# An FFN layer on one core: another order of loads, rounding passes and tail, and part of the rounding of weight tile 1 on GpSimd

**Profiler page.** How to read it: one execution, slowest core, us unless ns; L and a number is a source line. 1 busy time by engine, 2 the same in 40 slices (tenths; PEclk the granted TensorE clock), 3 DMA queues, 4 the chain that set the end, 5 groups by cost and what they waited for, 6 DMA issues and landing times.

```text
span 50.2 us, 667 instructions
## 1 busy us (share of the span) xinstructions
PE 43.2 (86%) x199; PEld 32.5 (65%) x199; DVE 39.8 (79%) x73; ACT 26.9 (54%) x45; POOL 7.8 (16%) x17
## 2 busy tenths in 40 slices
PE   2995799999999999499999999999999989997000
PEld 1330497978786886287787887887878849963000
DVE  2739898699999889999998799999476497976500
ACT  0953429977790591973609669270837548680000
POOL 3039704003991000000000000000000000008100
PEclk9999999999999999999999999999999999999965
DMA  0599999999940000000000000000000000410393
GB/s 0 124 313 320 331 353 400 416 411 417 411 196 0 0 0 0 0 13 0 0 0 0 0 7 0 0 0 0 0 0 0 0 0 0 149 67 0 121 385 121
DMA packets 2435, 5.71 MB, mean 114 GB/s; under 512 B 384, under 2 KB 640, under 8 KB 2432
## 3 DMA queue, kind: packets, MB, share of 16 engines
q1 hardware_dynamic: 2144, 5.40, 29.5%
q10 hardware_dynamic: 288, 0.28, 1.6%
HBM read 4.63 MB, written 1.05 MB: 113 GB/s over the span
## 4 chain that ended last, share of the span: by engine, by line
PE 46%; DVE 28%; ACT 9%; DMA 5%; issue 4%; DVEq 1%
PE gu L539 26%; PE acc L547 17%; DVE fuse L430 6%; DMA const_in<-in_consts_dram 5%; DVE w_in L354 4%; DVE w_q L360 4%; DVE h_lo L411 4%; DVE f_lo L438 4%; ACT w_big L229 3%; DVE gu L398 3%; PE acc L512 2%; ACT f_hi L271 2%; DVE res L443 1%; DVE w_big L348 1%; DVEq L71 1%
## 5 line engine op out<-in xcount | busy, mean ns | idle before, releaser
L539 PE MATMUL gu<-h_hi,w_q 128*128 128x512 f32 (+1 forms) x52 | 15.3, 382 | 0.8 <-DVE w_q L360 0.7
L539 PE MATMUL gu<-h_lo,w_q 128*128 128x512 f32 (+1 forms) x52 | 15.1, 377 | 0.0
L271 ACT CAST f_hi<-fuse 128x512 fp32r<-128x512 f32 (+1 forms) x13 | 7.7, 589 | 12.5 <-DVE fuse L430 12.5
L539 PEld LDWEIGHTS gu<-h_hi,w_q 128*128 128x128 f32 x52 | 9.3, 188 | 3.5 <-issue 1.1
L438 DVE TENSOR_TENSOR f_lo<-fuse,f_hi 128x512 fp32r<-128x512 f32 (+1 forms) x13 | 9.0, 689 | 2.7 <-ACT f_hi L271 1.8
L539 PEld LDWEIGHTS gu<-h_lo,w_q 128*128 128x128 f32 x52 | 9.5, 188 | 2.0
L430 DVE SCALAR_TENSOR_TENSOR fuse<-gu,const_in,silu 128x512 f32<-128x512 f32 (+1 forms) x13 | 9.2, 706 | 0.5 <-issue 0.3
L264 ACT ACTIVATE silu<-gu,const_in 128x512 f32<-128x512 f32 (+1 forms) x13 | 8.4, 648 | 0.8 <-PE gu L539 0.8
L547 PE MATMUL acc<-f_hi,w_q 128*128 128x512 f32 (+1 forms) x25 | 8.1, 388 | 0.1
L547 PE MATMUL acc<-f_lo,w_q 128*128 128x512 f32 (+1 forms) x25 | 8.1, 391 | 0.0
L354 DVE TENSOR_TENSOR w_in<-w_in,w_big 128x768 f32<-128x768 f32 (+2 forms) x7 | 5.8, 830 | 0.7 <-ACT w_big L229 0.6
(11 more groups left out here) (36 smaller groups left out, 23.3 us busy)
## 6 DMA issues: line engine op xcount, KB each, us to landing
w_in<-in_weights_dram SPq DMA_DIRECT2D x5, 384.0 KB, 7.0
x_sb<-in_x_dram SPq DMA_DIRECT2D x2, 512.0 KB, 4.8
x_tok<-in_x_by_time_dram SPq DMA_DIRECT2D x1, 1024.0 KB, 9.4
out_dram<-res SPq DMA_DIRECT2D x3, 256.0 KB, 2.4
w_in<-in_weights_dram SPq DMA_DIRECT2D x1, 256.0 KB, 4.4
out_dram<-res ACTq DMA_DIRECT2D x1, 256.0 KB, 2.6
const_in<-in_consts_dram SPq DMA_DIRECT2D x1, 151.0 KB, 2.3
w_in<-in_weights_dram SPq DMA_DIRECT2D x1, 128.0 KB, 6.1
```

The source lines that it names most:

```text
L271: nc.scalar.copy(f_hi[:, s % SLOTS, cols], fuse[:, s % SLOTS, cols]).then_inc(f_hi_made, 1)
L539: last = nc.tensor.matmul(gu[:, (s + q) % 2, part, cols], w_q[:, i, col:col + P], h[:, n, k, cols], start=(v == 0 and k == 0), stop=(v == ...
```

**Starting point.**

- median of 3 runs: 52.3 us (52.09 to 52.34)
- the profiled execution: 51.97 us
- its span, first to last instruction: 50.2 us
- mean granted TensorE clock: 0.98
- PE busy: 43.2 us (86%)
- DVE busy: 39.8 us (79%)
- ACT busy: 26.9 us (54%)
- POOL busy: 7.8 us (16%)

**Computes.**

```python
w = weights[subjects]; b = bias[subjects]             # (32, 32, 32), (32, 32)
h = einsum('bct,bcd->bdt', x, w) + b[:, :, None]      # x: (32, 32, 256)
def qmm(v, w, s):                                     # weights rounded to float8_e4m3
    return einsum('bsi,io->bso', v, w.astype(float8_e4m3fn).astype(v.dtype)) * s
out = x + qmm(silu(qmm(h, gate_w, gate_scale)) * qmm(h, up_w, up_scale), down_w, down_scale)
```

**Patch.**

- The loads: x is laid out so that each half comes in two parts of 128 time steps with 2 KB runs. Half 0 is one load still, half 1 two. Tile 1 is loaded in two parts as tile 0 is, its gate and up columns between the two parts of x's half 1; the down columns of tile 0 and tile 2 follow, and then the down columns of tile 1.
- One block copy of half 1 goes from ScalarE to VectorE.
- The rounding: the power of tile 1 is cut into gate/up and down. VectorE does power(1, gate/up) ahead of the sum of tile 0 and all four rest-of-h behind it; power(2) stands under step 0, the sum of tile 2 under step 1. ScalarE's big(1) is 512 columns wide and stands ahead of the h_hi of half 1.
- The down columns of tile 1 are rounded by GpSimd, as its third piece; VectorE's list has no such piece any more.
- The tail: gate_up(11) piece 0 stands ahead of down(9), piece 1 behind it, then down(10), and the down blocks of step 11 piece by piece, both output blocks of each. The finish of the last block is cut into two of 256 columns with a store each (from ScalarE and SyncE). ScalarE and GpSimd finish block 0 of half 0 in place of block 1, and VectorE block 1 in place of block 0. There are five stores.

```diff
-        BIGS = ((0, 0, GU), (1, 0, WCOL), (0, GU, WCOL)) + tuple((i, 0, WCOL) for i in range(2, IC))
-        DVE_PIECES = ((0, 0, GU), (0, GU, WCOL), (2, 0, WCOL), (1, GU, WCOL)) + tuple((i, 0, WCOL) for i in range(3, IC))
-        POOL_PIECES = ((1, 0, GU // 2), (1, GU // 2, GU))
-
-        ACT_BLOCKS = ((0, 1), (0, 1))
-        POOL_BLOCKS = ((), (2, 3))
-        DVE_BLOCKS = ((2, 3), ())
+        BIGS = ((0, 0, GU), (1, 0, GU), (0, GU, WCOL), (2, 0, WCOL), (1, GU, WCOL)) + tuple((i, 0, WCOL) for i in range(3, IC))
+        DVE_PIECES = ((0, 0, GU), (0, GU, WCOL), (2, 0, WCOL)) + tuple((i, 0, WCOL) for i in range(3, IC))
+        POOL_PIECES = ((1, 0, GU // 2), (1, GU // 2, GU), (1, GU, WCOL))
+
+        ACT_BLOCKS = ((0, 1), (0,))
+        POOL_BLOCKS = ((), (1, 2))
+        DVE_BLOCKS = ((2, 3), (3,))
...
             sp.dma_start(const_in[:], consts).then_inc(const_ld, 16)
+            sp.dma_start(x_sb[:, 0], x[0].rearrange("k p g t -> p k g t")).then_inc(x_ld[0][0], 16)
+            load_gate_up(0)
             load_x(0)
-            sp.dma_start(w_in[:, 0, 0:GU], weights[0, :, 0:GU]).then_inc(w_ld[0], 16)
+            load_gate_up(1)
             load_x(1)
-            load_w(1)
-            sp.dma_start(w_in[:, 0, GU:WCOL], weights[0, :, GU:WCOL]).then_inc(w_down_ld, 16)
-            for i in range(2, IC):
+            load_down(0)
+            load_w(2)
+            load_down(1)
+            for i in range(3, IC):
                 load_w(i)
...
             big(0)
             high_of_h(0, 1)
+            big(1)
             high_of_h(1, 0)
             high_of_h(1, 1)
-            big(1)
...
                 if s == 0:
+                    round_of(s)
                     big(2)
-                elif s == 3:
-                    big(4)
+                    continue
+                if s <= 3:
+                    big(s + 2)
+                elif s in (5, 6):
+                    big(s + 1)
                 round_of(s)
-                if s == 1:
-                    big(3)
-                elif s in (4, 5):
-                    big(s + 1)
-
+
+            s = STEPS - 1
+            silu_of(s, 0, PIECES[0])
+
+            act.wait_ge(y0_made, 1)
+            nc.scalar.activation(y_sc[:], acc[:, 0], ACT.Copy, scale=down_col[:, 0:1]).then_inc(y_scaled, 1)
+            silu_of(s, 1, PIECES[1])
...
             power(0, 0, GU)
-            rest_of_h(0, 0)
+            dve.wait_ge(tree_level[1], BITS)
+            for j in DVE_BLOCKS[1]:
+                nc.vector.tensor_copy(*block_of(1, j)).then_inc(cond_placed[1], 1)
+            power(1, 0, GU)
             add_big(0)
             take_big(0)
-            power(1)
-            rest_of_h(0, 1)
-            rest_of_h(1, 0)
-            rest_of_h(1, 1)
-            power(0, GU, WCOL)
+            for n in range(HALVES):
+                for k in range(KC):
+                    rest_of_h(n, k)
...
             for s in range(STEPS - 1):
                 fuse_of(s)
                 if s == 0:
-                    add_big(1)
+                    power(0, GU, WCOL)
+                    power(2)
                 elif s == 1:
-                    power(2)
+                    add_big(2)
                 elif s == 2:
-                    take_big(2)
                     power(3)
                 elif s == 3:
-                    add_big(4)
+                    add_big(3)
                 elif s == 4:
                     power(4)
                 elif s == 5:
+                    add_big(4)
+                elif s == 6:
                     add_big(5)
...
                 rest_of(s)
                 if s == 0:
+                    add_big(1)
                     take_big(1)
                 elif s == 1:
-                    add_big(2)
-                elif s == 2:
-                    add_big(3)
+                    power(1, GU, WCOL)
+                    take_big(2)
+                elif s == 3:
                     take_big(3)
-                elif s == 3:
-                    take_big(4)
                 elif s == 4:
                     power(5)
                 elif s == 5:
+                    take_big(4)
+                elif s == 6:
                     take_big(5)
-                elif s == 6:
-                    take_big(6)
-
+
+            s = STEPS - 1
+            fuse_of(s, 0, PIECES[0])
+            dve.wait_ge(x_tok_ld, 16)
+            dve.wait_ge(y0_made, 2)
+            finish(0, 1)
+            fuse_of(s, 1, PIECES[1])
             for q in range(LAST):
-                fuse_of(STEPS - 1, q, PIECES[q])
-            for q in range(LAST):
-                rest_of(STEPS - 1, q, PIECES[q])
-            for b in range(TB):
-                dve.wait_ge(y1_made, b + 1)
-                finish(1, b)
+                rest_of(s, q, PIECES[q])
+            dve.wait_ge(y1_made, 1)
+            finish(1, 0)
+            dve.wait_ge(y1_made, 2)
+            for cols in PIECES:
+                finish(1, 1, cols)
...
-            down_times(s - 2, 0).then_inc(y0_made, 1)
+            gate_up(s, 0, PIECES[0])
+            pe.wait_ge(f_hi_made, s - 1)
+            pe.wait_ge(f_lo_made, s - 1)
+            for b in range(TB):
+                down_block(s - 2, 0, b)
+                down_block(s - 2, 1, b).then_inc(y0_made, 1)
+            gate_up(s, 1, PIECES[1])
+            for v, part_made in enumerate((f_hi_made, f_lo_made)):
+                pe.wait_ge(part_made, s)
+                for b in range(TB):
+                    down_block(s - 1, v, b)
             for q in range(LAST):
-                gate_up(s, q, PIECES[q])
-            down_times(s - 2, 1).then_inc(y0_made, 1)
...
+                pe.wait_ge(f_hi_made, s + q + 1)
+                for b in range(TB):
+                    down_block(s, 0, b, PIECES[q])
+                pe.wait_ge(f_lo_made, s + q + 1)
+                for b in range(TB):
+                    last = down_block(s, 1, b, PIECES[q])
+                    if q == LAST - 1:
+                        last.then_inc(y1_made, 1)
```

More of the change, by code:

```diff
@@ L25, in adaln_ffn @@
 ):
-    _, _, GH, T = x.shape
+    HALVES, KC, _, GH, _ = x.shape
     C = D = 32
@@ L31, in adaln_ffn @@
     G = B // J
-    KC = T // P
+    T = KC * P
     IC = weights.shape[0]
-    HALVES = 2
     TOK = B * D // HALVES
@@ L79, in sem @@
             return ctx.enter_context(nc.semaphore(name))
-        x_sb = sb("x_sb", [P, G, T])
+        x_sb = sb("x_sb", [P, HALVES, KC, GH, P])
         subj_i = sb("subj_i", [P, G + B], I32)
@@ L124, in adaln_ffn @@
         x_tok_ld = sem("x_tok_ld")
-        x_ld = [sem(f"x_ld{n}") for n in range(HALVES)]
+        x_ld = [[sem("x_ld0")], [sem(f"x_ld1_{k}") for k in range(KC)]]
         w_ld = [sem(f"w_ld{i}") for i in range(IC)]
-        w_down_ld = sem("w_down_ld")
+        w_down_ld = [sem(f"w_down_ld{i}") for i in range(2)]
         warm_set = sem("warm_set")
@@ L194, in _, with load_x, load_gate_up, load_down @@
         def _(sp):
-            def load_x(n):
-                sp.dma_start(x_sb[:, n * GH:(n + 1) * GH], x[n]).then_inc(x_ld[n], 16)
+            def load_x(k):
+                sp.dma_start(x_sb[:, 1, k], x[1, k]).then_inc(x_ld[1][k], 16)
+            def load_gate_up(i):
+                sp.dma_start(w_in[:, i, 0:GU], weights[i, :, 0:GU]).then_inc(w_ld[i], 16)
+            def load_down(i):
+                sp.dma_start(w_in[:, i, GU:WCOL], weights[i, :, GU:WCOL]).then_inc(w_down_ld[i], 16)
             def load_w(i):
@@ L214, in _ @@
             sp.wait_ge(res_dve, 1)
+            store(1, 0, TOK)
+            sp.wait_ge(res_pool, 1)
             store(0, 0, TOK)
@@ L217, in _ @@
             store(0, TOK, 2 * TOK)
-            sp.wait_ge(res_dve, 3)
-            store(1, TOK, 2 * TOK)
-            sp.wait_ge(stored, 16 * 4)
+            sp.wait_ge(res_dve, 4)
+            store(1, TOK + TOK // 2, 2 * TOK)
+            sp.wait_ge(stored, 16 * 5)
         @block.scalar
@@ L341, in _ @@
             pool.wait_ge(y_scaled, 1)
-            nc.gpsimd.tensor_tensor(res[:, 1, 0], y_sc[:], x_tok[:, 1, 0], ALU.add).then_inc(res_pool, 1)
+            nc.gpsimd.tensor_tensor(res[:, 0, 0], y_sc[:], x_tok[:, 0, 0], ALU.add).then_inc(res_pool, 1)
         @block.vector
@@ L346, in power @@
             def power(i, lo=0, hi=WCOL):
-                dve.wait_ge(w_down_ld if i == 0 and lo == GU else w_ld[i], 16)
+                dve.wait_ge(w_down_ld[i] if lo == GU else w_ld[i], 16)
                 nc.vector.tensor_scalar(w_big[:, i, lo:hi].bitcast(U32), w_in[:, i, lo:hi].bitcast(U32), EXPONENT,
@@ L440, in rest_of, with finish @@
                                         ALU.subtract).then_inc(f_lo_made, 1)
-            def finish(n, b):
-                nc.vector.scalar_tensor_tensor(res[:, b, n], acc[:, TB * n + b], down_col[:, b:b + 1],
-                                               x_tok[:, b, n], ALU.mult, ALU.add).then_inc(res_dve, 1)
+            def finish(n, b, cols=slice(0, TOK)):
```

(13 more changed lines are left out.)

25 lines of the change are left out of this document (6 added, 19 removed).

**Effect.** The kernel now needs 4.0% less time.

The changed kernel takes 49.99 us in the median (49.97 to 50.52), the kernel before 52.2 (52.09 to 52.34); the ratio is 0.960 (95% interval 0.954 to 0.966).

What follows compares the result with a forecast made beforehand. TensorE was taken to bound the middle (21 to 38 us), leaving its start, its stall and the tail to gain. Terms summed to -1.46: 50.5 us profiled, 50.8 median after adding 0.33; forecast range 50.4 to 51.2, with rivals 50.3 to 51.5.

Steps and rivals of the forecast that it cites:

- first gate matmul: Start: with one ScalarE block copy fewer and an earlier power of tile 1, TensorE starts at 10.30, not 10.61: -0.31.
- stall before tile 2: TensorE's idle time before tile 2 goes entirely, as power(2) moves under step 0: -0.90.
- wait on f_lo(9), TensorE's tail: Tail: down(9) no longer waits for f_lo(9), -0.30; TensorE's new block order removes other waits, -0.20.
- last matmul's end to last finish's end: Tail: one finish of 0.71 and two of 256 columns follow the last matmul, 1.53 against 1.15: +0.40.
- last finish's end to the end of the span: End: the last store is half as large, 128 KB less, worth 0 to 0.33; taken as -0.15.
- free: End: SyncE's extra store and ScalarE's store wait for sums that are over earlier, so they cost nothing.
- The load in time: Start: tile 1's gate and up columns land at 7.9, against 8.22 wanted by VectorE's power; no cost taken.
- VectorE's slack at tile 5: Steps 5 and 6: tile 5 is ready at 32.8 to 33.1, wanted at 33.75; 0.7 to spare.
- rival A: VectorE becomes the bound and tile 5 comes 0.55 late, TensorE standing there: 51.35; chance 0.15.
- Rival C: GpSimd's third pair, tile 1's down columns, comes late; down(2) waits 2.2, end at 53.0, slower; chance 0.05.
- The -0.20 for TensorE's new order: Tail: step 10's down blocks stand ahead, cutting about 0.3 of TensorE waits by 0.20, bounds 0 and -0.3.
- Rival D: Tail no better: two more finishes behind the last matmul and three stores within 1 us; 51.5 at worst; chance 0.08.

Runs made afterwards that it cites:

- again: The changed kernel, unaltered, measured and profiled a second time; ratio 0.9625 to the kernel before, span 48.2 us.
- b_three_stores: The kernel before without ScalarE's store of one 128x512 output block, so two 256 KB stores close it, not three; ratio 0.9861, -0.72 us against the kernel before.
- late_store: The changed kernel with the store of GpSimd's finished block held back until the first closing store is issued; ratio 0.9762, +0.71 us against `again`.
- whole_last: The changed kernel with its last block finished in one 512-column operation and stored by one 256 KB store; ratio 0.9617, -0.04 us against `again`.
- old_blocks: The changed kernel with half 1's condition blocks copied as before: ScalarE two, GpSimd two, VectorE none; ratio 0.9692, +0.35 us against `again`.
- old_loads: The changed kernel with tile 1 in one 384 KB load behind both parts of x's half 1, other loads in the old order; ratio 0.9676, +0.27 us.
- old_tile2: The changed kernel with the passes on tile 2 where the kernel before had them, GpSimd's first four operations still early; ratio 0.9918, +1.53 us against `again`.
- old_tail: The changed kernel with the tail of before (TensorE's last blocks, finish, four 256 KB stores); ratio 0.9661, 50.34 us, +0.19 against `again`.
- dve_down: The changed kernel with tile 1's down columns summed and subtracted by VectorE under step 2, not by GpSimd; ratio 0.9619, no change against `again`.
- fast_close: The changed kernel with the first closing block also finished and stored in halves, and TensorE's last four blocks reordered; ratio 0.9624, 49.99 us.

**Why the forecast fell short.**

The terms of the sum against what the traces of before and of `again` show:

| term | forecast | measured | from |
|---|---|---|---|
| first gate matmul | -0.31 | -0.36 | 10.61, 10.25 |
| stall before tile 2 | -0.90 | -1.03 | gate_up(9) 35.07, 33.68, less the line above |
| wait on f_lo(9), TensorE's tail | -0.50 | -0.40 | last matmul's nominal end 45.90, 44.11, less the lines above |
| last matmul's end to last finish's end | +0.40 | +0.48 | 1.15, 1.63 |
| last finish's end to the end of the span | -0.15 | -0.69 | 3.15, 2.46 |
| sum | -1.46 | -2.00 | spans 50.2, 48.2 |

The first four terms miss by 0.05 to 0.13 each and cancel, which is luck; the whole 0.54 stands in the fifth.

**The step that failed is the price of the closing stores.** The prediction priced the last store by its own size, "128 KB less are worth 0 to 0.33", and took -0.15. It treated the three stores as free of each other. The runs show one transfer: -0.72 with one store fewer at the same last store (`b_three_stores`), +0.71 with one more (`late_store`), nothing for the last store's size (`whole_last`). What the change does there is to take 262 KB out of that transfer, by having the block of ScalarE and GpSimd done early; the prediction called these stores "free" and looked at their waits alone. The rows had it: the landings in the earlier trace rows run from 2.0 to 2.7 us for stores of the same size, and in the changed kernel from 2.0 to 2.1. The Trainium skill (DMA: Bandwidth & Descriptors, "Issuing engines are not separate DMA queues") says that DMAs issued by SyncE and ScalarE run on the same 16 engines and interleave. The traces agree: without ScalarE's store the transfer of SyncE's two ended at 48.65 in place of 49.33. At the 385 GB/s of the trace, three stores of 262 KB take 2.04 us and two take 1.36; in `again`, where the last two are half as large, the two stores' worth took 1.46.

It follows that the +0.40 of the finishes was put on the path wrongly, though its size was nearly right (0.48): the end follows the first closing store and the bytes behind it, so finishes after the first lie beside the transfer, as `whole_last` shows. Along that path, from gate_up(9) to the issue of the first closing store the change gains 0.05 (11.35, 11.30), and from there to the end 0.56 (3.78, 3.22); the forecast gave the same stretch -0.25. Within the tail the two errors are one and the same.

**The median.** The prediction added 0.33 for the median of three runs, 52.3. The median of 11 further executions is 52.02, so the profiled 51.97 was an ordinary one, and the changed kernel's medians (49.99 and 50.06) lie within 0.1 of its profiled 49.97 as well. Some 0.28 of the 0.81 between 50.8 and 49.99 is this; the stores' 0.54 is the rest. Without the 0.33 the low end of the range would have been about 50.0, so the miss took both. The stated upper end, 51.5, does not follow from the sum's own bound of -0.5 either, which gives 51.8; it played no part.

**What held.** The start: -0.31 forecast, -0.36 measured, and `old_blocks` takes 0.35 away. The load in time: it landed at 7.1, not 7.9; in `old_loads`, with the load later, power(1) waits for it as the condition named says, though its cost is not separated there. The stall before tile 2 and its cause, with GpSimd's contention a side matter. VectorE's slack at tile 5, 1.03 where 0.7 was forecast, so rival A did not occur; TensorE is busy throughout from 20 to 37 us in `again` (17.00 of 17.00, as in the earlier trace rows). Rival C did not occur either, but its mechanism showed in `old_tile2` at the place named. The f_lo(9) term was right in size (0.31 in `old_tail`), and the early rounding alone removes that wait, as it shows. The -0.20 for TensorE's new order did not come from the order: `old_tail` has TensorE's last matmul as early without it. Rival D, a worse end, was the wrong side of the same question: the finishes did cost 0.48, and the stores gave back more.

**GpSimd's part** in the title of the change is worth nothing by itself (`dve_down`). It cost VectorE less than feared: f_lo at 20.22 took 0.92 for 0.69, and GpSimd itself was slowed more, 1.05 for 0.74 beside VectorE's power at 19.45.

**What to carry to other kernels.**

Price the close of a kernel as one transfer: the first closing store's issue, plus the time until bytes move (0.85 us here), all bytes issued from then on at the rate that the DMA columns show, and the last landing (0.9 here). An output block that can be finished early is worth its transfer time, here 0.7 us, even when no engine was waiting for it, less what the order that brings it forward costs the other finishes, here 0.47. When two traces are compared in the tail, count from a point behind the start, as one of them may have begun late. And work moved off an engine that has slack gives nothing, while the passes that must be early for it (here one power of 256 columns) can cost some 0.7 us if they are not (the second stall of `old_tile2`).

**What was not expected of the hardware.**

- TensorE's pace at the start differs from execution to execution of one kernel: 128x128 matmuls followed each other at 0.117 us from the first in `again` and at 0.21 us until 6.9 us in the profiled execution of the first measurement, at a granted clock of 1.00 in the profile's rows for both. It cost that execution 0.4 us of span.
- GpSimd can be the one that waits: its operation of 256 columns took 1.05 us beside VectorE's power of 768 columns (`again`) and 1.06 beside an f_lo (`old_tile2`), both of which had started before it; beside h_lo it took 0.74. In the earlier trace rows it was lengthened by 0.06 at most.
- The closing stores moved at some 340 to 375 GB/s where part of them had 1 KB per partition (`again`, `late_store`), at 322 to 334 where all had (`fast_close`), and at 381 to 389 where all had 2 KB (the kernel before, `whole_last`).
